# A block of adaptive LayerNorm, windowed attention and feed-forward: the up projection is moved into the next step's out projection

## The chip, the cores and the metric

The kernel runs on one core of a Trainium2 chip. The metric is the device time of one execution in microseconds (us), as the median of several runs. The profile is one further execution of the same program.

## The reference, cut to what matters

The input is x of 8 batches, 2048 rows, 512 columns, in float32. For each batch six vectors of 512 are made from the condition c (`sa, ca, ga, sb, cb, gb`).

```
h = layernorm(x) * (1 + ca) + sa
q, k, v = split(h @ w_qkv.T)            # 16 heads of 32
# a query sees the first 16 positions and the 256 positions up to its own
x = x + ga * (attention(q, k, v) @ w_out.T)
h = layernorm(x) * (1 + cb) + sb
s = h @ Win + bin                       # 64 columns: the up projection
r = relu(s[..., None] * W1 + b1)        # 16 inner values for each column
g = sum(r * W2) + b2                    # folded back to 64
x = x + gb * (g @ Wout + bout)          # the down projection
```

## The kernel before

The 16384 rows are worked through in 64 steps of 256 rows (two tiles of 128). The steps stand in a loop over the 8 batches; its body holds the 8 steps of a batch one after the other. The loop's software pipeline spreads one chunk of rows over several steps: while the attention of one chunk is computed, the q, k and v of the next one are projected, and the out projection and the feed-forward of the one before are finished.

A step has 32 slots (`SLOTS`), one for each head of each tile. In every slot TensorE, ScalarE, VectorE and GpSimd do their share of the attention. T0 to T15 are the transposes of the probabilities of two heads (L1009, line 1009 of the profile) into `pt_bank`, which ScalarE copies out (L621). tail0 to tail3 are three more transposes (L1017, L1019) into the same bank, which ScalarE copies out too (L584). Scores go to `s_bank` (L952), where VectorE takes the row maxima, which ScalarE needs for the exponentials (L558). The products of probabilities and values go to `pv_bank` (L1038, L1041); VectorE normalizes them into `ot` (L785).

Between these pieces stands the dense work, in an order written out by hand: the list `DENSE` (name, number of atoms, weight of an atom). `share_out` deals its atoms to the 32 slots by their weights, and `dense` (on TensorE) issues one atom. The names are:

- OP0 and OP1: out projection of a tile of the chunk before (L928, 4 atoms of 128x512).
- QK0 to QK3: two halves of the next chunk's q and of its k (L920, 8 atoms of 128x256 each). V1 and V2: its v (L924, 4 atoms of 128x512).
- T1a, T1b: transposes of the first LayerNorm's result, four to a half (L913), which ScalarE modulates into `ht`. T2a, T2b: the same of the second LayerNorm into `h2t`.
- UP: the up projection from `h2t` (L931, 4 atoms of 128x256). VectorE adds the bias and writes `st` (L829).
- U0 to U7 are eight ReLUs on ScalarE from `st` (L611), A0 to A7 their sums on VectorE (L795, L798).
- G folds the sum (L935); VectorE adds a bias and writes `gt` (L835). DN0 and DN1: down projection of a tile (L938, one atom of 128x512).

In the profile an atom is two MATMUL rows; the text calls these two a pair.

All dense results go to two PSUM banks, `d_bank0` and `d_bank1`. `BANKS` says which names go to which bank and in what order they pass through it. A name may start only when the name before it on its bank has been copied out (by ScalarE, or by VectorE for OP, DN, UP and G). This is counted in the semaphores `dense_ready` and `dense_free`: `item` works out from the place in `BANKS` which count stands for a name, and each engine's queue is strictly in order, so a wait holds everything behind it.

`END` holds the slot in which a name's last atom stands. From it follow the slots of the work on the other engines: `ACT_SLOTS`, `DVE_SLOTS` and `POOL_SLOTS`. The slots of the ReLUs and of their sums are given by hand (`RELU_AT`, `ACC_AT`). For the four results in `SUMS` VectorE multiplies with the gate (L789) and GpSimd adds to the residual (L500), which SP then stores and loads anew. LN1 and LN2 are the statistics of the two LayerNorms on VectorE and GpSimd, X1 and X2 their normalized rows.

After the loop an epilogue finishes the last two chunks in the order of the list `EPI`.

Of the kernel before, what the change touches and what calls it, by code (L numbers as in the profile page):

```python
# [105 lines left out]
def attention_block(nc, x, w_qkv_t, w_out_t, win, bin_, w1, b1, w2, b2, wout, bout, c_t, wmod, out):  # L106
# [14 lines left out]
    with ExitStack() as ctx:  # L121
# [208 lines left out]
        def _(sp):  # L330
# [32 lines left out]
            def step(s):  # L363
# [12 lines left out]
                if s.place() == 0:  # L376
# [38 lines left out]
        def _(pool):  # L415
# [113 lines left out]
        def _(act):  # L529
# [355 lines left out]
        def _(pe):  # L885
# [266 lines left out]
```

## Time and profile before

| | |
|---|---|
| median of 3 runs | 3866.16 us (3853.53 to 3867.83) |
| the profiled execution's own time | 3863.52 us |
| its span, first to last instruction | 3861.8 us |
| mean granted clock of TensorE | 0.991 of full speed |
| TensorE matmuls busy | 3715.6 us (96%) |
| ScalarE busy | 2397.9 us (62%) |
| VectorE busy | 2210.2 us (57%) |
| GpSimd busy | 1482.7 us (38%) |
| DMA | mean 42 GB/s |

Busy time is what an engine spent in instructions that do work. Matmuls are pipelined, so their bars overlap and their ends are modelled. The profile also tells what ended an engine's idle time before an instruction: "[1.31 <-ACT kw L550]" means that the engine had been idle for 1.31 us and that line 550 on ScalarE released it. PE is TensorE's matmuls, PEld its weight loads, ACT ScalarE, DVE VectorE, POOL GpSimd, SP the queue that issues DMAs.

### The profile page before, as it was taken

Reading aid. Unit: us, or ns where it says so; the run is one execution under the profiler, and the core shown is the slowest. Engines: PE = TensorE matmul, PEld = TensorE weight load, DVE = VectorE, ACT = ScalarE, POOL = GpSimd, SP = SyncE. Lnnn points to the kernel's source line nnn. Section 1 sums busy time; section 2 is a strip of 40 time slices with the busy share of each in tenths; the row PEclk is TensorE's granted clock in tenths of the full one; section 3 lists DMA queues with packets and bytes.
Section 4 is the critical chain, followed back from the end, with each engine's and each line's share of the span. In section 5 each row is a group of like instructions: output and inputs, shape, how many; then the busy total and the mean of one; then the engine's idle time right before and its main releaser. Section 6 shows DMA issues by size and latency. Waiting matters only on the chain.

```text
span 3861.8 us, 128502 instructions
## 1 busy us (share of the span) xinstructions
PE 3715.6 (96%) x45209; PEld 2413.1 (62%) x45209; DVE 2210.2 (57%) x7648; ACT 2397.9 (62%) x6846; POOL 1482.7 (38%) x4039
## 2 busy tenths in 40 slices
PE   8999999999999999999999999999999999999997
PEld 6666666666666666666666666666666666566664
DVE  4555565565565565555555655655655655555554
ACT  2666656666566666666666666666666666566664
POOL 3343333343343443433433433434433434334333
PEclk9999999999999999999999999999999999999998
DMA  4111111111111111111111111111111111111110
GB/s 153 43 37 35 35 52 35 35 46 35 42 45 36 35 38 49 35 35 40 40 42 35 46 35 35 52 35 35 43 44 35 41 40 35 42 46 35 35 41 28
DMA packets 103417, 161.76 MB, mean 42 GB/s; under 512 B 14081, under 2 KB 46849, under 8 KB 102738
## 3 DMA queue, kind: packets, MB, share of 16 engines
q1 hardware_dynamic: 102738, 153.05, 12.2%
q8 instruction: 385, 6.31, 0.7%
q14 instruction: 294, 2.41, 0.2%
HBM read 84.31 MB, written 34.64 MB: 31 GB/s over the span
## 4 chain that ended last, share of the span: by engine, by line
PE 91%; ACT 4%; issue 4%; ACTq 0%; POOL 0%; DMA 0%; DVE 0%; POOLq 0%; SPq 0%; DVEq 0%
PE d_bank L920 23%; PE pt_bank L1009 13%; PE d_bank L928 12%; PE s_bank L952 9%; PE d_bank L924 9%; PE pv_bank L1038 9%; PE d_bank L931 4%; PE d_bank L913 3%; PE pv_bank L1041 3%; PE d_bank L938 3%; ACT probs L558 2%; PE pt_bank L1019 1%; PE d_bank L935 1%; ACT ht L536 1%; ACT kw L550 1%
## 5 line engine op out<-in xcount | busy, mean ns | idle before, releaser
L621 ACT ACTIVATE pts<-pt_bank 128x512 f32<-128x512 f32 (+1 forms) x1024 | 594.9, 581 | 1219.0 <-PE pt_bank L1009 1207.5
L920 PE MATMUL d_bank<-ht,wqkv 128*128 128x256 f32 x4160 | 1093.8, 384 | 1.3 <-issue 1.3
L491 POOL TENSOR_SCALAR_AFFINE_SELECT pts<-pts 128x256 f32<-128x256 f32 x896 | 366.2, 409 | 1810.9 <-ACT pts L621 1810.9
L558 ACT ACTIVATE probs<-probs,negm 128x272 f32<-128x272 f32 (+1 forms) x2052 | 1035.4, 507 | 0.7 <-DVE negm L765 0.6
L747 DVE COPY_PREDICATED s_bank<-beyond,s_bank 128x512 f32<-128x512 int8 x448 | 311.9, 696 | 1152.8 <-PE s_bank L952 1152.8
L920 PEld LDWEIGHTS d_bank<-ht,wqkv 128*128 128x128 f32 x4160 | 714.3, 191 | 171.3 <-issue 84.7
L765 DVE CUSTOM_DVE_ANT_0 probs<-s_bank,mask_none 128x272 f32<-128x272 f32 x1664 | 637.3, 437 | 56.9
L1009 PEld LDWEIGHTS pt_bank<-ident,probs 128*128 128x128 f32 x3968 | 470.6, 141 | 315.7 <-issue 206.2
L1009 PE MATMUL pt_bank<-ident,probs 128*128 128x128 f32 x3968 | 619.7, 277 | 26.7 <-issue 17.9
L493 POOL TENSOR_SCALAR_AFFINE_SELECT pts<-pts 128x256 f32<-128x256 f32 x1024 | 438.3, 428 | 276.0 <-ACT pts L621 276.0
L924 PE MATMUL d_bank<-wqkv,ht 128*128 128x512 f32 x1032 | 529.8, 606 | 0.0
L928 PE MATMUL d_bank<-wo,ot 128*128 128x512 f32 x1040 | 520.2, 603 | 1.2 <-DVE tmp L789 1.2
L1038 PE MATMUL pv_bank<-pts,vring 128*32 128x128 f32 x11568 | 424.1, 275 | 0.6 <-issue 0.6
L952 PE MATMUL s_bank<-kw,qt 32*32 32x304 f32 (+1 forms) x16448 | 398.3, 411 | 1.9 <-DVE negm L765 1.9
L558 ACT ACTIVATION_READ_ACCUMULATOR probs<-probs,negm 128x1 f32 x2052 | 396.1, 193 | 0.0
L1038 PEld LDWEIGHTS pv_bank<-pts,vring 128*32 128x32 f32 x11568 | 313.4, 110 | 122.1 <-issue 96.6
L500 POOL TENSOR_TENSOR x<-tmp,x 128x512 f32<-128x512 f32 x262 | 334.2, 1286 | 81.7 <-DVE tmp L789 81.7
L611 ACT ACTIVATE relu<-st,small 128x256 f32<-128x256 f32 x512 | 289.7, 590 | 0.0
L798 DVE SCALAR_TENSOR_TENSOR acc<-relu,small,acc 128x256 f32<-128x256 f32 x462 | 224.6, 486 | 113.2 <-ACT relu L611 86.6
L952 PEld LDWEIGHTS s_bank<-kw,qt 32*32 32x32 f32 x16448 | 119.4, 103 | 254.1 <-issue 251.9
L924 PEld LDWEIGHTS d_bank<-wqkv,ht 128*128 128x128 f32 x1032 | 170.5, 190 | 128.3 <-issue 123.0
L928 PEld LDWEIGHTS d_bank<-wo,ot 128*128 128x128 f32 x1040 | 175.5, 194 | 99.7 <-issue 97.9
(100 smaller groups left out, 3791.7 us busy)
## 6 DMA issues: line engine op xcount, KB each, us to landing
xin<-in_x SPq DMA_DIRECT2D x66, 512.0 KB, 4.8
x<-in_x SPq DMA_DIRECT2D x66, 512.0 KB, 3.7
out<-x SPq DMA_DIRECT2D x66, 512.0 KB, 2.8
kw<-kw SPq DMA_DIRECT2D x64, 512.0 KB, 4.2
gab<-scr_g SPq DMA_DIRECT2D x8, 512.0 KB, 4.4
wqkv<-in_w_qkv_t SPq DMA_DIRECT2D x1, 3072.0 KB, 20.9
wo<-in_wmod SPq DMA_DIRECT2D x1, 1024.0 KB, 5.4
x<-in_wmod SPq DMA_DIRECT2D x1, 1024.0 KB, 7.6
```

What stands on the lines that cost most here:

```text
L491: pool.affine_select(out=pair[:, :, FAR, :], in_=pair[:, :, DIAG, :], compare_op=ALU.is_ge, fill=0.0, base=-1, pattern=[[0, 2], [-1, P]], ...
L493: pool.affine_select(out=pair[:, :, DIAG, :], in_=pair[:, :, DIAG, :], compare_op=ALU.is_ge, fill=0.0, base=0, pattern=[[0, 2], [1, P]], c ...
L500: pool.tensor_tensor(x2[:, o, t, :], tmp[:, i % 2, :], x2[:, o, t, :], ALU.add).then_inc(add_done, 1)
L558: act.activation(probs[:, h, lo:KEPT], probs[:, h, lo:KEPT], ACT.Exp, scale=-1.0, bias=negm[:, tile, h:h + 1], accum_out=sums[:, tile, h:h ...
L621: act.activation(pts[:, h:h + 2, lo:3, :], pt_bank[:, :].rearrange("p (a b n) -> p a b n", a=2, b=2)[:, :, lo - 1:2, :], ACT.Copy).then_in ...
L765: dve.tensor_tensor_reduce(out=probs[:, h, lo:KEPT], in0=s_bank[:, h % 4, P + lo:WIN], in1=m[:, :], scale=-1.0, scalar=3e38, op0=ALU.add, ...
L920: return pe.matmul(bk[:, gi * CH:(gi + 1) * CH], wqkv[:, k, col:col + P], ht[:, par, k, :], start=k == 0, stop=k == KD - 1)
L924: return pe.matmul(bk[:, :], ht[:, par, k, t * P:(t + 1) * P], wqkv[:, k, 2 * D:3 * D], start=k == 0, stop=k == KD - 1)
L928: return pe.matmul(bk[:, :], ot[:, t, g, :], wo[:, g, :], start=g == 0, stop=g == G - 1)
L952: ins = pe.matmul(s_bank[r * DH:(r + 1) * DH, j, start_:end], qt[rows, par, g, q0:q0 + DH], kw[par][rows, g, at + start_:at + end], start= ...
L1009: ins = pe.transpose(pt_bank[:, to:to + P], probs[:, h + a, at:at + P], ident[:, :])
L1038: pe.matmul(pv_bank[j * DH:(j + 1) * DH, cols], vring[:, (slot0 + block_) % 4, h * DH:(h + 1) * DH], pts[:, h, block_, :], start=g == 2 * ...
```

## The change

UP no longer stands at the end of the step that made its input. It stands in the next step, inside that step's OP0: two atoms of OP0, the four of UP, the other two of OP0. So the first step's UP works on a zeroed `h2t` and the epilogue gets a second UP. The ReLUs and their sums move some three slots later. G moves from the middle of QK1 into OP1, DN0 from OP1 into V1, DN1 from V1 into QK2. The list on bank 0 now has nine names and the one on bank 1 seven, with other neighbours, so the counts are worked out for each bank by itself.

```diff
-DENSE = [("OP0", 4, 86), ("QK0", 8, 43), ("QK1", 4, 43), ("G", 1, 53), ("QK1", 4, 43), ("OP1", 2, 86), ("DN0", 1, 86),
-         ("OP1", 2, 86), ("V1", 2, 86), ("DN1", 1, 86), ("V1", 2, 86), ("QK2", 4, 43), ("T1a", 1, 44), ("QK2", 4, 43),
-         ("V2", 2, 86), ("T1b", 1, 44), ("V2", 2, 86), ("QK3", 2, 43), ("T2a", 1, 44), ("QK3", 3, 43), ("T2b", 1, 44),
-         ("QK3", 3, 43), ("UP", 4, 43)]
-
-BANKS = (("OP0", "QK1", "DN0", "V1", "T1a", "V2", "T2a", "T2b"), ("QK0", "G", "OP1", "DN1", "QK2", "T1b", "QK3", "UP"))
+DENSE = [("OP0", 2, 86), ("UP", 4, 43), ("OP0", 2, 86), ("QK0", 8, 43), ("QK1", 8, 43), ("OP1", 2, 86), ("G", 1, 53),
+         ("OP1", 2, 86), ("V1", 2, 86), ("DN0", 1, 86), ("V1", 2, 86), ("QK2", 2, 43), ("DN1", 1, 86), ("QK2", 3, 43),
+         ("T1a", 1, 44), ("QK2", 3, 43), ("V2", 2, 86), ("T1b", 1, 44), ("V2", 2, 86), ("QK3", 2, 43), ("T2a", 1, 44),
+         ("QK3", 3, 43), ("T2b", 1, 44), ("QK3", 3, 43)]
+
+BANKS = (("OP0", "QK1", "G", "V1", "DN1", "T1a", "V2", "T2a", "T2b"), ("UP", "QK0", "OP1", "DN0", "QK2", "T1b", "QK3"))
...
-PER_BANK = len(BANKS[0])
+PER_BANK = tuple(len(items) for items in BANKS)
...
-RELU_AT = [0, 1, 1, 2, 3, 4, 5, 5]
-ACC_AT = [1, 2, 2, 4, 4, 5, 6, 6]
-SUMS = ("OP0", "DN0", "OP1", "DN1")
+RELU_AT = [3, 3, 4, 5, 5, 6, 7, 8]
+ACC_AT = [4, 4, 5, 6, 6, 8, 8, 9]
+SUMS = ("OP0", "OP1", "DN0", "DN1")
...
-            pool.memset(st[:, :], 0.0).then_inc(const_done, 1)
+            pool.memset(h2t[:, :, :], 0.0).then_inc(const_done, 1)
...
                     if j == 0:
-                        act.wait_ge(*s.taken("UP", 1))
+                        act.wait_ge(*s.taken("UP"))
...
                     elif name == "UP":
-                        pe.wait_ge(*s.taken("T2b"))
+                        pe.wait_ge(*s.taken("T2b", 1))
...
-        EPI = ["OP0", "G", "OP1", "DN0", "DN1", "T2a", "T2b", "UP", "G_", "DN0_", "DN1_"]
+        EPI = ["UP", "OP0", "G", "OP1", "DN0", "DN1", "T2a", "T2b", "UP_", "G_", "DN0_", "DN1_"]
...
+            def epi_up(name):
+                dve.wait_ge(*epi_ready(name))
+                bk = epi_item(name)[0]
+                dve.tensor_scalar(st[:, :], d_bank[bk][:, 0:CH], binc, None, ALU.add).then_inc(dense_free[bk], 1)
+
+            epi_up("UP")
             normalize(last, 0)
             epi_hidden(last, "G")
```

The first place is on TensorE. Before, at the end of a step: T2b (L913), the last atoms of QK3 (L920), T15 (L1009) between them, then UP (L931) on the bank of QK3 and the scores.

```order
L913 MATMUL d_bank0<-ident,xn 128x128 [waits xn_ready,dense_free0]
L913 MATMUL d_bank0<-ident,xn 128x128 x3
L920 MATMUL d_bank1<-ht,wqkv 128x256 x2
L1003 REGISTER_ALU [waits e_ready]
L1009 MATMUL pt_bank<-ident,probs 128x128 [waits pt_free]
L1009 MATMUL pt_bank<-ident,probs 128x128 x3
L920 MATMUL d_bank1<-ht,wqkv 128x256
L1053 REGISTER_ALU [waits dense_free1]
L931 MATMUL d_bank1<-h2t,win2 128x256 [waits dense_free0]
L931 MATMUL d_bank1<-h2t,win2 128x256
```

In the changed program (whose lines stand four further down) UP, now L935, comes after the first atoms of the next step's OP0 (L932) and tail0 (L1021, L1023); T1 (L1013) stands between its atoms.

```order
L932 MATMUL d_bank0<-wo,ot 128x512 [waits o_ready]
L932 MATMUL d_bank0<-wo,ot 128x512
L1018 REGISTER_ALU
L1020 REGISTER_ALU [waits pack_done,rr_ready]
L1021 MATMUL pt_bank<-ident,ppack 128x128 [waits pt_free]
L1023 MATMUL pt_bank<-ident,rrep 128x128 x2
L1053 REGISTER_ALU
L935 MATMUL d_bank1<-h2t,win2 128x256 [waits dense_free0,dense_free1]
L935 MATMUL d_bank1<-h2t,win2 128x256 x2
L1007 REGISTER_ALU [waits e_ready]
L1013 MATMUL pt_bank<-ident,probs 128x128 [waits pt_free]
L1013 MATMUL pt_bank<-ident,probs 128x128 x3
```

So T0, two atoms of OP0 and tail0 now stand between QK3 and UP.

The second place is on ScalarE, around slots 8 and 9. Before, between the copy of T4 (L621) and that of tail1 (L584) stand two exponentials (L558); QK1's copy (L546) follows.

```order
L621 ACTIVATE pts<-pt_bank 128x2x256 [waits pv_ready]
L557 REGISTER_ALU
L558 ACTIVATE probs,sums<-probs,negm 128x272 [waits m_ready]
L557 REGISTER_ALU
L558 ACTIVATE probs,sums<-probs,negm 128x272 [waits m_ready]
L582 REGISTER_ALU
L584 ACTIVATE tails<-pt_bank 128x384 [waits o_ready,pt_ready]
L603 REGISTER_ALU
L546 ACTIVATE qt<-d_bank0 128x512 [waits dense_ready0]
```

In the changed program QK0's copy (L546, from bank 1) and the last ReLU U7 (L611) stand there as well.

```order
L621 ACTIVATE pts<-pt_bank 128x2x256 [waits pv_ready]
L557 REGISTER_ALU
L558 ACTIVATE probs,sums<-probs,negm 128x272 [waits m_ready]
L603 REGISTER_ALU
L546 ACTIVATE qt<-d_bank1 128x512 [waits dense_ready1]
L610 REGISTER_ALU
L611 ACTIVATE relu<-st,small 128x256 [waits acc_done]
L557 REGISTER_ALU
L558 ACTIVATE probs,sums<-probs,negm 128x272 [waits m_ready]
L582 REGISTER_ALU
L584 ACTIVATE tails<-pt_bank 128x384 [waits o_ready,pt_ready]
```

Two pieces of work moved in ahead of the copy of the tail.

The third place is on TensorE near the end of the changed step: T2a (L917 on bank 0) and T2b on the same bank, with QK3 (L924) and T15 (L1013) between. Before, a group of scores and a group of values stood between them too.

```order
L917 MATMUL d_bank0<-ident,xn 128x128 [waits xn_ready]
L917 MATMUL d_bank0<-ident,xn 128x128 x3
L924 MATMUL d_bank1<-ht,wqkv 128x256 x2
L1007 REGISTER_ALU [waits e_ready]
L1013 MATMUL pt_bank<-ident,probs 128x128 [waits pt_free]
L1013 MATMUL pt_bank<-ident,probs 128x128 x3
L924 MATMUL d_bank1<-ht,wqkv 128x256
L1053 REGISTER_ALU
L917 MATMUL d_bank0<-ident,xn 128x128 [waits xn_ready,dense_free0]
```

So T2a and T2b have moved together.

## Rows read from the trace of the kernel before

**Rows 1.** The profile's busy times: us, share of the span, instructions.

```profile
PE 3715.6 (96%) x45209; PEld 2413.1 (62%) x45209; DVE 2210.2 (57%) x7648; ACT 2397.9 (62%) x6846; POOL 1482.7 (38%) x4039
```

**Rows 2.** Who waited for whom: us in total, times, longest.

```profile
PE d_bank L931 <- ACT kw L550: 84.0, 64, 1.3
```

**Rows 3.** Timeline of TensorE, end of a step: start, us, instruction, idle before.

```profile
2053.37 0.60 PE L1009 MATMUL pt_bank<-ident,probs 128*128 128x128 f32 x4
2053.81 0.60 PE L920 MATMUL d_bank<-ht,wqkv 128*128 128x256 f32 x2
2055.72 1.13 PE L931 MATMUL d_bank<-h2t,win 128*128 128x256 f32 x4 [1.31 <-ACT kw L550]
...
2114.45 1.13 PE L931 MATMUL d_bank<-h2t,win 128*128 128x256 f32 x4 [1.31 <-ACT kw L550]
```

**Rows 4.** Timelines of TensorE and ScalarE around T13.

```profile
2104.19 0.59 PE L920 MATMUL d_bank<-ht,wqkv 128*128 128x256 f32 x2
2104.92 0.66 PE L1009 MATMUL pt_bank<-ident,probs 128*128 128x128 f32 x4
...
2102.98 1.01 ACT L536 ACTIVATE ht<-d_bank,modt 128x256 f32<-128x256 f32 x2
...
2104.38 0.48 ACT L584 ACTIVATE tails<-pt_bank 128x384 f32<-128x384 f32 x1
```

**Rows 5.** Timeline of TensorE around tail2.

```profile
2087.61 1.02 PE L938 MATMUL d_bank<-wout,gt 65*128 65x512 f32 x2
2088.54 0.33 PE L1017 MATMUL pt_bank<-ident,ppack 128*128 128x128 f32 x1
```

**Rows 6.** Timeline of TensorE from T4 to T5.

```profile
2072.44 0.60 PE L1009 MATMUL pt_bank<-ident,probs 128*128 128x128 f32 x4
...
2074.84 1.46 PE L920 MATMUL d_bank<-ht,wqkv 128*128 128x256 f32 x6
2076.14 0.60 PE L1009 MATMUL pt_bank<-ident,probs 128*128 128x128 f32 x4
```

**Rows 7.** Timeline of ScalarE, slots 5 to 8.

```profile
2069.39 1.08 ACT L611 ACTIVATE relu<-st,small 128x256 f32<-128x256 f32 x2
2070.37 0.58 ACT L621 ACTIVATE pts<-pt_bank 128x512 f32<-128x512 f32 x1
2070.85 0.51 ACT L558 ACTIVATE probs<-probs,negm 128x272 f32<-128x272 f32 x1
...
2071.35 0.58 ACT L546 ACTIVATE qt<-d_bank 128x512 f32<-128x512 f32 x1
...
2073.16 0.60 ACT L621 ACTIVATE pts<-pt_bank 128x512 f32<-128x512 f32 x1 [0.72 <-PE pt_bank L1009]
```

**Rows 8.** Timelines of TensorE and VectorE around the second LayerNorm's statistics.

```profile
2085.48 0.80 PE L952 MATMUL s_bank<-kw,qt 32*32 32x304 f32 x32
...
2088.82 0.69 DVE L789 TENSOR_TENSOR tmp<-d_bank,gab 128x512 f32<-128x512 f32 x1
...
2091.57 0.17 DVE L682 TENSOR_SCALAR rs<-shifted 128x2 int32<-128x2 int32 x1
```

**Rows 9.** Timelines of TensorE and VectorE in the epilogue.

```profile
3816.68 3.70 PE L928 MATMUL d_bank<-wo,ot 128*128 128x512 f32 x8
3821.76 0.62 PE L935 MATMUL d_bank<-acc,fold 128*64 128x256 f32 x2 [1.38 <-DVE acc L798]
...
3850.94 1.08 PE L935 MATMUL d_bank<-acc,fold 128*64 128x256 f32 x2 [5.85 <-DVE acc L798]
...
3845.12 0.48 DVE L879 TENSOR_SCALAR st<-d_bank,small 128x256 f32<-128x256 f32 x1 [7.13 <-PE d_bank L931]
```

**Rows 10.** Waits of the DMA queue SP: us in total, times, longest.

```profile
SPq L375 <- PE s_bank L952: 1867.0, 64, 32.7
SPq L396 <- POOL x L500: 1481.6, 64, 24.6
```

**Rows 11.** Timeline of TensorE at the start of a batch, after the loop's branch.

```profile
537.38 0.43 PE L1009 MATMUL pt_bank<-ident,probs 128*128 128x128 f32 x2 [2.93 <-issue]
```

More of the change, by code:

```diff
@@ L24 @@
 GROUPS, QUADS, PAIRS = SLOTS // 4, SLOTS // 8, SLOTS // 2
-DENSE = [("OP0", 4, 86), ("QK0", 8, 43), ("QK1", 4, 43), ("G", 1, 53), ("QK1", 4, 43), ("OP1", 2, 86), ("DN0", 1, 86),
-         ("OP1", 2, 86), ("V1", 2, 86), ("DN1", 1, 86), ("V1", 2, 86), ("QK2", 4, 43), ("T1a", 1, 44), ("QK2", 4, 43),
-         ("V2", 2, 86), ("T1b", 1, 44), ("V2", 2, 86), ("QK3", 2, 43), ("T2a", 1, 44), ("QK3", 3, 43), ("T2b", 1, 44),
-         ("QK3", 3, 43), ("UP", 4, 43)]
-BANKS = (("OP0", "QK1", "DN0", "V1", "T1a", "V2", "T2a", "T2b"), ("QK0", "G", "OP1", "DN1", "QK2", "T1b", "QK3", "UP"))
-ORDER = [name for items in zip(*BANKS) for name in items]
+DENSE = [("OP0", 2, 86), ("UP", 4, 43), ("OP0", 2, 86), ("QK0", 8, 43), ("QK1", 8, 43), ("OP1", 2, 86), ("G", 1, 53),
[3 rows of a table added]
+BANKS = (("OP0", "QK1", "G", "V1", "DN1", "T1a", "V2", "T2a", "T2b"), ("UP", "QK0", "OP1", "DN0", "QK2", "T1b", "QK3"))
+ORDER = [name for items in BANKS for name in items]
 ATOMS = {name: sum(n for other, n, _ in DENSE if other == name) for name in ORDER}
-PER_BANK = len(BANKS[0])
+PER_BANK = tuple(len(items) for items in BANKS)
 PRO = (5, 4)
@@ L240, in item @@
                 bk = 0 if name in BANKS[0] else 1
-                return bk, self.n(PER_BANK, PRO[bk] + BANKS[bk].index(name) - PER_BANK * back)
+                return bk, self.n(PER_BANK[bk], PRO[bk] + BANKS[bk].index(name) - PER_BANK[bk] * back)
             def ready(self, name, back=0):
@@ L310, in attention_block @@
         ZEROED = CONST + 2
-        EPI = ["OP0", "G", "OP1", "DN0", "DN1", "T2a", "T2b", "UP", "G_", "DN0_", "DN1_"]
+        EPI = ["UP", "OP0", "G", "OP1", "DN0", "DN1", "T2a", "T2b", "UP_", "G_", "DN0_", "DN1_"]
         def epi_item(name):
             i = EPI.index(name)
-            return i % 2, PER_BANK * NC + PRO[i % 2] + i // 2
+            return i % 2, PER_BANK[i % 2] * NC + PRO[i % 2] + i // 2
         def epi_ready(name):
@@ L379, in step @@
                     row = scr_g[s.b, :, :].rearrange("a n -> (a n)").rearrange("(o n) -> o n", o=1)
-                    valued = value(s.n(PER_BANK, PRO[0]))
+                    valued = value(s.n(PER_BANK[0], PRO[0]))
                     sp.dma_start(gab[:, (s.b + 1) % 2, :, :].rearrange("p a n -> p (a n)"),
@@ L648, in _ @@
             tail(last, 0)
-            act.wait_ge(*last.taken("UP", 1))
+            act.wait_ge(*epi_taken("UP"))
             hidden(last)
@@ L654, in _ @@
                 modulate(d_bank[bk], h2t, half, SB_, CB_, NB, dense_free[bk])
-            act.wait_ge(*epi_taken("UP"))
+            act.wait_ge(*epi_taken("UP_"))
             hidden(beyond_last)
@@ L876, in _ @@
             normalized((last, 2), xn, x2[:, 1, :, :])
-            dve.wait_ge(*epi_ready("UP"))
-            bk = epi_item("UP")[0]
-            dve.tensor_scalar(st[:, :], d_bank[bk][:, 0:CH], binc, None, ALU.add).then_inc(dense_free[bk], 1)
+            epi_up("UP_")
             epi_hidden(beyond_last, "G_")
@@ L1106, in _ @@
                 elif name == "UP":
+                    pe.wait_ge(*beyond_last.taken("T2b", 2))
+                elif name == "UP_":
                     pe.wait_ge(*epi_taken("T2a"))
@@ L1115, in _ @@
                         ins = transpose_xn(bank_, "ab".index(name[2]))
-                    elif name == "UP":
+                    elif name[:2] == "UP":
                         ins = ffn_up(bank_, atom)
```

## The prediction

> **What bounds the kernel now.** I read the busy times first, then the waits, then the timeline of one ordinary step at the places where TensorE waits. TensorE is busy 96% of the span and no other engine passes 62% [rows 1]: a step is as long as TensorE's queue, plus the stretches in which that queue stands still. All times below are us.
>
> The longest such stretch is the up projection (UP, L931) waiting for ScalarE's copy of the keys out of PSUM (L550): 64 times 1.31, 84.0 in all [rows 2]. Rows 3 show it in one step. QK3's last two matmuls start at 2053.81. Matmuls of 256 columns follow each other every 0.217 (six take 1.30 from 2074.84 to 2076.14 [rows 6]), so UP could start at 2054.24; it starts at 2055.72. QK3 and UP stand on the same bank with nothing between, and ScalarE has two other things to do before that copy. The loss by starts is 1.48, not 1.31, since the idle column counts from the end of a busy bar that outlasts the issue. UP's first four instructions then take 1.13 where four at the usual pace take 1.03 (six take 1.46 [rows 6], less two at 0.217): another 0.10. So 1.58 a step.
>
> The Trainium skill (Perfetto Trace Analysis, section Identifying the Most-Contended Engine) says that matmul busy share is a poor measure of the room left, because matmuls are pipelined. By the idle column alone this term is 84 in all, by the starts 101; the trace sides with the page.
>
> A second stretch is T13, the transposes of the fourteenth pair of heads. They could start at 2104.62 (two instructions after 2104.19) and start at 2104.92, with 0.66 busy where the same four take 0.60 [rows 4, 6]: 0.36 a step. They wait for ScalarE's copy of the tail (L584, ends 2104.86), which stands behind the two modulations of T1b (1.01) [rows 4]. A third is tiny: tail2 comes 0.93 after DN1's pair where 0.87 is the pace, 0.07, with a restart like the others some 0.12 [rows 5].
>
> **What the change removes.** (1) UP's wait. UP now stands after T0, two pairs of OP0 and tail0: 0.44, 1.73 and 0.33, so 2.5 of TensorE work lie between QK3's end and UP. In rows 3 the copy freed the bank 1.48 after QK3's issue. In the new order ScalarE's row from T15's start is 0.72 until its copy begins, 0.48 copy, 0.50, T2b's modulation 1.01, 0.50: 3.2 [rows 4, 7]. TensorE has issued QK3's last matmul by 3.5, so the key copy then finds ScalarE free and frees the bank some 0.9 after that; the spare is about 1.5. UP's other wait, for T2b's modulation, ends earlier. Gain 1.58.
>
> (2) T13's wait. In the new order tail3 stands before T1b on both engines, so the tail copy no longer stands behind the modulations. From T12's start ScalarE needs 0.72 to begin its copy (2072.44 to 2073.16 [rows 6, 7]), then 0.48 copy, two exponentials of 0.50 and 0.48 for the tail: 2.7. TensorE reaches T13 after T12, V2's first three pairs, tail3 and T1b: 0.44 + 2.60 + 0.33 + 0.44 = 3.8. Gain 0.36.
>
> Together 1.94 a step.
>
> **What it adds.** (3) tail3 now follows T12 and one pair of V2, exactly what stands before tail2 (T8 and one pair): it takes over that wait, 0.12.
>
> (4) T5. The eight ReLUs move three slots later, and U7 and QK0's copy now stand between the copy of T4 and that of tail1, for which T5 waits. From T4's start ScalarE needs 0.72 + 0.48 (copy) + 0.50 + 0.50 (QK0) + 0.49 (U7) + 0.50, then 0.48 for the tail [rows 4, 7]; the signal takes 0.06 (2104.86 to 2104.92 [rows 4]): 3.73. TensorE needs T4 0.44, three QK pairs 1.30, tail1 0.33, four QK pairs 1.73: 3.80 [rows 6]. Spare 0.07: covered, but barely.
>
> (5) QK2. It follows DN0 on its bank, and VectorE reaches DN0's product only after the second LayerNorm's statistics. Today the statistics end 6.26 after the start of the scores (2085.48 to 2091.57 + 0.17), with DN1's product ahead of them (0.69 busy at 2088.82) [rows 8]. Without that, some 0.6 from start to start, they end at 5.65, and DN0's product and the signal at 6.4. TensorE needs scores 0.73 to 0.80, five pairs of 0.87, T8 and T9 0.44 each, tail2 0.33 and its wait 0.12: 6.4 to 6.5. Spare 0 to 0.1.
>
> (6) T2b now follows T2a on bank 0 with only three QK pairs and T15 between. From T14's start ScalarE needs 0.72 + 0.48 + two exponentials 1.0 + 1.01 + 0.06 = 3.27; TensorE reaches T2b after T14, T2a and T15 at 0.44 and five QK pairs at 0.43: 3.5. Spare 0.2.
>
> For (4) and (5) I take 0.04 each; bounds: 0, and 0.36 each as T13 showed. Net 1.94 - 0.12 - 0.08 = 1.74, say 1.75 a step, with bounds of 1.2 and 1.94.
>
> (7) First steps of a batch. Eight steps start with two transposes instead of four, seven of them after a branch in which TensorE issues nothing for up to 2.93 [rows 11]. They give TensorE less work to cover ScalarE's with; I take half, 0.9, bounds 0 and 1.94.
>
> (8) The epilogue gets one more UP. It starts where OP0 started, 3816.68, is done after 1.73 + 0.17, and VectorE's bias starts at 3818.7. From that bias to G took 5.82 in the later half of the epilogue (3845.12 to 3850.94), so G starts at 3824.5 and not 3821.76 [rows 9]: 2.8 lost, bounds 0 and 5. The zeroing of h2t in place of st lies in the setup under loads: 0.
>
> (9) The queues that the step moves past. The four sums go OP0, OP1, DN0, DN1, the last five slots or about 9 later, and SP's store and reload of the residual with it. SP now waits 1481.6 for that sum and then 1867.0 for the next step's scores, so 29.2 a step are spare behind the sum [rows 10]: nothing is late. POOL, busy 38% [rows 1], gets no new work; its adds stand behind the masks that the values need. The register operations that the new counts need stand in queues that run ahead: 0.
>
> **Sum.** 56 x 1.75 + 8 x 0.9 - 2.8 = 98.0 + 7.2 - 2.8 = 102.4. The profiled execution took 3863.5, so 3761; the median of the runs is 2.6 higher. I predict **3762**.
>
> **Rivals.**
> A: the tight places wait. (4), (5) and (6) have spares of 0.07, 0 to 0.1 and 0.2, and one slower wake-up on ScalarE or VectorE turns each into a wait with its restart. For it: T13 was such a chain and lost 0.36. Against: the three are sums of steady rows, and a wait at one place gives the next one slack. At 0.2 to 0.7 a step the time is 3773 to 3802, at 0.4 it is 3784.
> The Trainium skill (Perfetto Trace Analysis, section Optimizing Tensor Performance) says that independent groups should rotate through the banks, so that one's copy overlaps the next one's matmuls. The change sets more neighbours on one bank (T2a and T2b, DN1, T1a and V2). By that rule, with the 1.48 that UP lost put on T2b in each of 56 steps, the time would be 3845; the row on UP agrees with the rule where nothing stands between, and at T2b 1.74 of other matmuls do.
>
> B: the change doesn't do what it says. ScalarE now has T2b's modulation and QK3's copy close together, and OP0 (bank 0, after T2b) or UP waits for them in the new step as UP does now. That leaves 0 to 0.3 a step: 3845 to 3866. Against: T2b's modulation is over 2.7 after T15's start, by the sum in (1), and OP0 comes at 3.9, after T0; at UP the spare is 1.5.
>
> C: slower. U0 is the first ReLU, and everything behind it on ScalarE (all copies of probabilities) stands still until VectorE has written st. ScalarE reaches U0 about 2.2 after T1's start; st should be there after 1.8 (UP's last pair 1.04, the bias 0.48, two signals). A late st costs nothing up to 0.4, nor up to about 2 more, for which ScalarE waits for T2 anyway. Only beyond 4.1 does the loss exceed 1.75 a step; at 5 late (2.6 - 1.75 = 0.85 x 64) the kernel takes 3918. What speaks for it is that VectorE does UP's bias in order behind row maxima; against it, those belong to scores that are issued before the step begins.
>
> **Chances.** Forecast (3742 to 3773) 0.70; A 0.20; B 0.05; C 0.03; 0.02 for something else on the faster side. About 0.5%, 19, is what a measurement of this kernel can tell from no change. Faster 0.92 (forecast, A, the rest), same 0.05 (B), slower 0.03 (C). The range goes from 3744 (no new wait, first steps in full: 64 x 1.94 - 2.8 = 121) to 3800 (A to its end), which leaves out C, B and the worst of A.
>
> **What would show it.** Right: UP's matmuls start without idle time and from step to step 57.0 apart instead of 58.73 [rows 3]; ScalarE's copy of the tail is no longer T13's releaser; a wait of under 0.1 at tail3; T5, QK2 and T2b at the usual pace. Wrong: TensorE weight loads or matmuls at T5 wait for L584, at QK2 for VectorE's product, or at T2b for the modulation, more than 0.1 a step; idle time of ScalarE before U0; steps further apart than 57.5.

## The result, and the profile after

The changed kernel takes 3761.92 us (median of 4 runs, 3755.79 to 3769.16), the kernel before 3862.6 us in the same session. The ratio is 0.9742, with a 95% interval of 0.9711 to 0.9774. The profiled execution of the changed kernel took 3769.16 with a span of 3767.1; it is the slowest of the four and lies 7 above the median. Its granted clock of 0.991 is that of before.

First the busy times of the changed kernel, us and share of the span, then who TensorE waited for: us in total, times, longest.

```profile
PE 3703.7 (98%) x45217; PEld 2412.2 (64%) x45217; DVE 2231.7 (59%) x7649; ACT 2419.3 (64%) x6846; POOL 1508.0 (40%) x4039
```

```profile
PE pt_bank L1013 <- issue: 25.9, 7, 4.7
PE d_bank L939 <- DVE acc L798: 8.3, 2, 5.8
...
PE pt_bank L1013 <- ACT tails L584: 2.1, 8, 0.3
```

The 84.0 of UP [rows 2] are gone, and nothing of its kind has come: TensorE's share rises from 96% to 98% [rows 1]. Two entries are left that repeat: seven waits for "issue", behind the loop's branch, and eight short ones at T5.

The timeline of TensorE in the changed kernel, in order of time: the start of a batch behind the branch, then pieces of one step (the third of its batch) and of the next ones, a later batch's start, then the epilogue. UP is now L935, T0 to T15 are L1013, the tails L1021, QK L924, V L928.

```profile
519.92 1.13 PE L924 MATMUL d_bank<-ht,wqkv 128*128 128x256 f32 x4
524.89 0.68 PE L1013 MATMUL pt_bank<-ident,probs 128*128 128x128 f32 x2 [3.84 <-issue]
525.37 3.32 PE L932 MATMUL d_bank<-wo,ot 128*128 128x512 f32 x4
528.52 0.27 PE L1021 MATMUL pt_bank<-ident,ppack 128*128 128x128 f32 x1
...
2009.23 1.46 PE L935 MATMUL d_bank<-h2t,win 128*128 128x256 f32 x6
2010.53 0.60 PE L1013 MATMUL pt_bank<-ident,probs 128*128 128x128 f32 x4
...
2022.78 1.89 PE L924 MATMUL d_bank<-ht,wqkv 128*128 128x256 f32 x8
2024.51 0.60 PE L1013 MATMUL pt_bank<-ident,probs 128*128 128x128 f32 x4
...
2039.31 1.02 PE L928 MATMUL d_bank<-wqkv,ht 128*128 128x512 f32 x2
2040.23 0.70 PE L924 MATMUL d_bank<-ht,wqkv 128*128 128x256 f32 x2
...
2050.10 1.02 PE L928 MATMUL d_bank<-wqkv,ht 128*128 128x512 f32 x2
2051.03 0.33 PE L1021 MATMUL pt_bank<-ident,ppack 128*128 128x128 f32 x1
...
2052.71 1.02 PE L928 MATMUL d_bank<-wqkv,ht 128*128 128x512 f32 x2
2053.57 0.60 PE L1013 MATMUL pt_bank<-ident,probs 128*128 128x128 f32 x4
...
2066.27 1.46 PE L935 MATMUL d_bank<-h2t,win 128*128 128x256 f32 x6
...
2096.35 1.02 PE L928 MATMUL d_bank<-wqkv,ht 128*128 128x512 f32 x2
2097.21 0.64 PE L924 MATMUL d_bank<-ht,wqkv 128*128 128x256 f32 x2
...
2123.19 1.46 PE L935 MATMUL d_bank<-h2t,win 128*128 128x256 f32 x6
...
2806.88 1.92 PE L932 MATMUL d_bank<-wo,ot 128*128 128x512 f32 x4
2808.64 0.27 PE L1021 MATMUL pt_bank<-ident,ppack 128*128 128x128 f32 x1
...
3717.58 1.99 PE L935 MATMUL d_bank<-h2t,win 128*128 128x256 f32 x8
3719.41 3.60 PE L932 MATMUL d_bank<-wo,ot 128*128 128x512 f32 x8
3725.42 0.62 PE L939 MATMUL d_bank<-acc,fold 128*64 128x256 f32 x2 [2.41 <-DVE acc L798]
```

UP starts without idle time and six of its matmuls take 1.46, the usual pace [rows 3]. T13 starts 0.86 after its V2 pair, with 0.60 busy and no wait [rows 4]. tail3 comes 0.93 after its pair, which is tail2's old wait [rows 5]. T5 comes 1.73 after QK's first of eight matmuls: at pace. QK2 starts 0.92 after the V1 pair and its two take 0.70, so it waits a little. That is so in two steps of eight; in the others it starts 0.86 after the pair, as at 2097.21. From 2066.27 to 2123.19 UP follows UP after 56.92, the ordinary step; the step shown ahead of it takes 57.04.

At the branch TensorE idles 3.84 where it idled 2.93 [rows 11], and the four out projections behind it take 3.15 until the tail. At 2806.88, behind another turn of the same branch, they take 1.76. The granted clock of these two stretches (start and end, length, TensorE's busy time and instructions, granted clock, DMA) tells them apart:

```profile
525.37:528.24 2.87, 2.87 (x5) 0.50 0.02 6
2806.88:2808.64 1.76, 1.76 (x7) 1.00 0.08 19
```

After the idle time at the first branch TensorE runs at the lower of its two levels, 1.2 GHz, for some 3 us; at the other turn it stays at 2.4 GHz. In this execution the clock falls so at six of the seven branches, and in that of the kernel before at six of its seven as well.

ScalarE and VectorE at the same places of the changed kernel: the key copy, the copy of tail1 ahead of T5, and DN0's product ahead of QK2.

```profile
2006.95 0.60 ACT L550 ACTIVATE kw<-d_bank 128x512 f32<-128x512 f32 x1 [0.50 <-PE d_bank L924]
2007.47 0.60 ACT L621 ACTIVATE pts<-pt_bank 128x512 f32<-128x512 f32 x1
...
2023.90 0.48 ACT L584 ACTIVATE tails<-pt_bank 128x384 f32<-128x384 f32 x1
...
2039.20 0.17 DVE L682 TENSOR_SCALAR rs<-shifted 128x2 int32<-128x2 int32 x1
2039.48 0.69 DVE L789 TENSOR_TENSOR tmp<-d_bank,gab 128x512 f32<-128x512 f32 x1
```

The key copy ends near 2007.5, 1.7 before UP wants the bank. The copy of tail1 ends at 2024.38 and T5 starts at 2024.51, so with the signal's 0.06 the spare is the 0.07 of the prediction. DN0's product ends at 2040.17, and QK2 starts 0.06 later.

Where the 100 us came from is seen by cutting every step at the starts of its four groups of values (V0 to V3, L1038 or L1042). In ordinary steps:

| stretch | before | changed |
|---|---|---|
| V3 to the next V0 (UP) | 15.99 | 14.42 |
| V0 to V1 (T5) | 14.31 | 14.41 |
| V1 to V2 (QK2) | 14.07 | 13.98 |
| V2 to V3 (T13, tail3) | 14.36 | 14.11 |
| step | 58.73 | 56.92 |

The stretches do not hold the same atoms in the two kernels, so they compare only where the work has the same weight. V3 to V0 has gained T2a (0.44) and a pair of QK3 (0.43) and lost a pair of OP0 (0.87); V2 to V3 has lost those two and gained DN1 (0.87). Between V0 and V2 work has moved both ways (G one way, two pairs of QK the other), so these two stretches are taken together: 28.38 before, 28.39 in the changed kernel.

Counted from V3 to V3 (the first from the product that zeroes `pv_bank`, at 69.22), the 64 steps of the two profiled executions split like this: the 56 other steps take 3279.9 and 3181.6, the 8 first steps of a batch 455.2 and 455.7. What follows the last V3 takes 57.5 and 60.6 (span end 3861.8 less 3804.33; 3767.1 less 3706.52).

### The profile page after: what moved, and what is told of

It is laid out like the page before. It is cut to its first block, busy times and chain, and to the rows that moved or that the text cites. A ratio compares the mean times of both kernels' runs of the same rounds, so it can differ in the third digit from the quotient of the medians.

```text
span 3767.1 us, 130248 instructions
## 1 busy us (share of the span) xinstructions
PE 3703.7 (98%) x45217; PEld 2412.2 (64%) x45217; DVE 2231.7 (59%) x7649; ACT 2419.3 (64%) x6846; POOL 1508.0 (40%) x4039
## 4 chain that ended last, share of the span: by engine, by line
PE 97%; issue 2%; DVE 1%; ACT 0%; POOL 0%; DMA 0%; POOLq 0%; ACTq 0%; SPq 0%; DVEq 0%
PE d_bank L924 24%; PE pt_bank L1013 13%; PE d_bank L928 12%; PE d_bank L932 12%; PE s_bank L956 10%; PE pv_bank L1042 9%; PE d_bank L917 3%; PE d_bank L935 3%; PE pv_bank L1045 3%; PE d_bank L942 3%; PE pt_bank L1023 1%; PE pt_bank L1021 1%; PE d_bank L939 1%; PE s_bank L892 1%; DVE s_bank L747 0%
## 5 line engine op out<-in xcount | busy, mean ns | idle before, releaser
L621 ACT ACTIVATE pts<-pt_bank 128x512 f32<-128x512 f32 (+1 forms) x1024 | 596.9, 583 | 1089.5 <-PE pt_bank L1013 1083.1
L924 PE MATMUL d_bank<-ht,wqkv 128*128 128x256 f32 x4160 | 1104.0, 386 | 1.3 <-issue 1.3
L558 ACT ACTIVATE probs<-probs,negm 128x272 f32<-128x272 f32 (+1 forms) x2052 | 1034.6, 506 | 7.1 <-DVE negm L765 7.1
L491 POOL TENSOR_SCALAR_AFFINE_SELECT pts<-pts 128x256 f32<-128x256 f32 x896 | 370.5, 413 | 1606.2 <-ACT pts L621 1605.2
L924 PEld LDWEIGHTS d_bank<-ht,wqkv 128*128 128x128 f32 x4160 | 715.8, 190 | 246.7 <-issue 151.5
L1013 PE MATMUL pt_bank<-ident,probs 128*128 128x128 f32 x3968 | 620.1, 278 | 28.0 <-issue 25.9
L1013 PEld LDWEIGHTS pt_bank<-ident,probs 128*128 128x128 f32 x3968 | 467.6, 141 | 265.0 <-issue 206.2
L493 POOL TENSOR_SCALAR_AFFINE_SELECT pts<-pts 128x256 f32<-128x256 f32 x1024 | 456.3, 446 | 268.7 <-ACT pts L621 268.7
L928 PE MATMUL d_bank<-wqkv,ht 128*128 128x512 f32 x1032 | 534.2, 600 | 0.0
L932 PE MATMUL d_bank<-wo,ot 128*128 128x512 f32 x1040 | 521.3, 605 | 1.2 <-DVE tmp L789 1.2
L1042 PE MATMUL pv_bank<-pts,vring 128*32 128x128 f32 x11568 | 423.6, 275 | 0.9 <-issue 0.9
L558 ACT ACTIVATION_READ_ACCUMULATOR probs<-probs,negm 128x1 f32 x2052 | 394.7, 192 | 0.0
L1042 PEld LDWEIGHTS pv_bank<-pts,vring 128*32 128x32 f32 x11568 | 312.9, 110 | 122.4 <-issue 90.7
L611 ACT ACTIVATE relu<-st,small 128x256 f32<-128x256 f32 x512 | 290.4, 592 | 0.0
L798 DVE SCALAR_TENSOR_TENSOR acc<-relu,small,acc 128x256 f32<-128x256 f32 x462 | 239.7, 519 | 42.0 <-ACT relu L611 12.7
L932 PEld LDWEIGHTS d_bank<-wo,ot 128*128 128x128 f32 x1040 | 181.1, 194 | 76.8 <-issue 68.4
L1045 PE MATMUL pv_bank<-tails,vp 128*32 128x128 f32 x4112 | 214.0, 273 | 0.0
```

The costliest lines, as they stand in the source:

```text
L491: pool.affine_select(out=pair[:, :, FAR, :], in_=pair[:, :, DIAG, :], compare_op=ALU.is_ge, fill=0.0, base=-1, pattern=[[0, 2], [-1, P]], ...
L493: pool.affine_select(out=pair[:, :, DIAG, :], in_=pair[:, :, DIAG, :], compare_op=ALU.is_ge, fill=0.0, base=0, pattern=[[0, 2], [1, P]], c ...
L558: act.activation(probs[:, h, lo:KEPT], probs[:, h, lo:KEPT], ACT.Exp, scale=-1.0, bias=negm[:, tile, h:h + 1], accum_out=sums[:, tile, h:h ...
L621: act.activation(pts[:, h:h + 2, lo:3, :], pt_bank[:, :].rearrange("p (a b n) -> p a b n", a=2, b=2)[:, :, lo - 1:2, :], ACT.Copy).then_in ...
L924: return pe.matmul(bk[:, gi * CH:(gi + 1) * CH], wqkv[:, k, col:col + P], ht[:, par, k, :], start=k == 0, stop=k == KD - 1)
L928: return pe.matmul(bk[:, :], ht[:, par, k, t * P:(t + 1) * P], wqkv[:, k, 2 * D:3 * D], start=k == 0, stop=k == KD - 1)
```

## The experiments

Times are medians; the kernel before took 3860.8 to 3862.0 in these sessions. A plain "step" is an ordinary one.

**UP put back to the end of the step, the rest of the change kept.**

```diff
-DENSE = [("OP0", 2, 86), ("UP", 4, 43), ("OP0", 2, 86), ("QK0", 8, 43), ("QK1", 8, 43), ("OP1", 2, 86), ("G", 1, 53),
+DENSE = [("OP0", 4, 86), ("QK0", 8, 43), ("QK1", 8, 43), ("OP1", 2, 86), ("G", 1, 53),
...
-         ("QK3", 3, 43), ("T2b", 1, 44), ("QK3", 3, 43)]
+         ("QK3", 3, 43), ("T2b", 1, 44), ("QK3", 3, 43), ("UP", 4, 43)]
```

> The changed kernel with UP alone put back to the end of the step (behind QK3 on its bank), so the epilogue has one UP again; the sums, G, the down projections and the ReLUs keep the change's arrangement. Without UP ahead of them the places shift by a slot, T1b stands ahead of tail3 again, and VectorE reaches DN0's product ahead of LN2's statistics. Theory (the whole gain hangs on what stands between QK3 and UP): UP waits 1.3 by the idle column again in every step, T13 about 0.3, so 1.94 - 0.12 a step is given back and the epilogue's 3 us are won: 3860 to 3868, like the kernel before. Rival (the later fold, sums and ReLUs carry part of the gain by themselves): UP waits less than 1.0, or the time lies below 3845.

Measured: 3957.39, ratio to before 1.0246 [1.023, 1.0261], 96 slower than the kernel before, which neither theory held. UP's wait was back (84.0 in all), but V2 waited as well. The timelines of this run, of TensorE, ScalarE and VectorE in turn (its TensorE lines stand one lower in number: V is L927, UP L934):

```profile
2088.72 0.60 PE L923 MATMUL d_bank<-ht,wqkv 128*128 128x256 f32 x2
2089.99 1.13 PE L927 MATMUL d_bank<-wqkv,ht 128*128 128x512 f32 x2 [0.68 <-ACT ht L536]
...
2087.92 0.52 ACT L558 ACTIVATE probs<-probs,negm 128x272 f32<-128x272 f32 x1 [1.01 <-DVE negm L765]
...
2088.95 0.99 ACT L536 ACTIVATE ht<-d_bank,modt 128x256 f32<-128x256 f32 x2
...
2085.56 1.14 DVE L689 TENSOR_SCALAR xn<-x,mv,rs 128x512 f32<-128x512 f32 x2 [2.20 <-POOL rs L468]
```

Read from the bottom: without UP ahead of it OP1 ends a slot earlier, and X2, whose slot is OP1's plus five, comes too early. VectorE stands 2.20 for GpSimd's Newton steps with the row maxima behind it; ScalarE waits 1.01 for a maximum, its modulation of T1a comes late, and V2, next on that bank, waits 0.68.

**The same with X2 two slots later**, so that only UP (and T1b's place) is undone:

```diff
-                     (9, "LN1"), (13, "X1"), (aside(END["OP1"] + 2), "LN2"), (aside(END["OP1"] + 5), "X2"))
+                     (9, "LN1"), (13, "X1"), (aside(END["OP1"] + 2), "LN2"), (aside(END["OP1"] + 7), "X2"))
```

> The run with UP put back to the end of the step, mended: the normalized rows of the second LayerNorm (X2) stand two slots later on VectorE, as in the kernel before, so that VectorE does not wait for GpSimd with the row maxima behind it. Theory (the gain hangs on UP's and T1b's places, and the 95 us that the other run lost beyond the kernel before were that wait): steps of 56.92 + 1.57 for UP + 0.24 for T13 and tail3, 58.7 as in the kernel before, V2 without a wait for the modulation, 3856 to 3866. Rival 1 (T1a and V2 as neighbours on one bank are what costs): V2 still waits 0.7, 3910 or more. Rival 2 (the later sums, fold and ReLUs gain by themselves): below 3850.

Measured: 3860.66, ratio 0.9993 [0.9984, 1.0002]; the step is 58.54. V2's wait is gone, so the 96 us were X2's. V3 to V0 takes 15.99 as before and V2 to V3 takes 14.36 as before. So the change is nothing without UP's new place and the order of T1b and tail3, which give 1.62 of the 1.81 a step. The later sums and folds give 0.19 (58.73 to 58.54), 11 in the 56 other steps. The time does not show it: in the profiled execution the first steps took 7 more (462.4 against 455.2), 5.5 of them from V3 to V0, over the branch.

**UP in the next step, but right behind T0.**

```diff
-DENSE = [("OP0", 2, 86), ("UP", 4, 43), ("OP0", 2, 86), ("QK0", 8, 43), ("QK1", 8, 43), ("OP1", 2, 86), ("G", 1, 53),
+DENSE = [("UP", 4, 43), ("OP0", 4, 86), ("QK0", 8, 43), ("QK1", 8, 43), ("OP1", 2, 86), ("G", 1, 53),
```

> The changed kernel with UP ahead of all of OP0, behind T0 only; every other place but those of OP0's own atoms stays. Theory (what counts is how much of TensorE's work covers ScalarE's key copy): in the changed kernel's trace the key copy ends near 2007.47 and the first dense atom behind T0 starts at 2007.18, so UP waits some 0.35 by starts and 0.1 for the restart, 0.4 to 0.45 in 56 steps or more: 3785 to 3792. Rival 1 (any place in the next step will do, since T0 lies between): same as the changed kernel, 3762. Rival 2 (neighbours on one bank cost a full 1.5 as at the old place, as nothing but a transposition lies between): 3845 or more.

Measured: 3793.35, ratio 0.982 [0.9805, 0.9835], just above the range. Who waited, in this run:

```profile
PE d_bank L935 <- ACT kw L550: 18.3, 56, 0.3
```

The step is 57.51, 0.59 more than 56.92, over the 0.45: UP starts 0.50 late, not 0.35. The copy was taken to end where ScalarE's next bar starts, 2007.47; its own bar ends at 2007.55, and the signal comes on top. Any place in the next step will not do.

**T1b alone, in the kernel before.** The first edit missed its aim. It moves T1b behind V2's third pair, but the dealing by weights leaves it ahead of tail3, only 0.87 later.

```diff
-         ("V2", 2, 86), ("T1b", 1, 44), ("V2", 2, 86), ("QK3", 2, 43), ("T2a", 1, 44), ("QK3", 3, 43), ("T2b", 1, 44),
+         ("V2", 3, 86), ("T1b", 1, 44), ("V2", 1, 86), ("QK3", 2, 43), ("T2a", 1, 44), ("QK3", 3, 43), ("T2b", 1, 44),
```

> The kernel before with one thing of the change alone: T1b stands behind tail3 and three pairs of V2, not ahead of them, on TensorE and ScalarE. Theory: T13's wait of 0.36 a step goes and tail3 takes 0.12, net 0.24 in 64 steps, 15 us: 3845 to 3850. Rival (TensorE runs into UP's wait at the end of the step whatever was won ahead of it, since ScalarE sets that end): T13's wait goes in the trace but UP's grows by as much, 3858 to 3866.

Measured: 3883.99, ratio 1.0055 [1.0041, 1.0069], slower; the step is 59.05, 0.32 more, all of it from V2 to V3 (14.67). A T1b that ends later makes ScalarE's modulation and the copy of tail3 behind it later, and QK3 waits for the modulation too. That speaks for the chain, but does not test the order. The second edit does, from the other side:

```diff
-         ("V2", 2, 86), ("T1b", 1, 44), ("V2", 2, 86), ("QK3", 2, 43), ("T2a", 1, 44), ("QK3", 3, 43), ("T2b", 1, 44),
+         ("V2", 1, 86), ("T1b", 1, 44), ("V2", 3, 86), ("QK3", 2, 43), ("T2a", 1, 44), ("QK3", 3, 43), ("T2b", 1, 44),
```

> The kernel before with T1b one place earlier, ahead of V2's second pair and of T12, so that its modulation is done before ScalarE comes to the copy of tail3. Theory (T13's 0.36 is lost to the modulation ahead of that copy, and is won by any order that parts them): T13 at pace, steps of 58.73 - 0.36 = 58.4, 23 us less, 3838 to 3843. Rival (the end of the step takes it back, as ScalarE sets when UP may start): UP's wait grows by 0.3, 3858 to 3866.

Measured: 3832.11, ratio 0.9926 [0.9913, 0.9938], 30 less and so 6 beyond the range. The step is 58.33; V2 to V3 takes 13.95, 0.41 less. UP's wait is the same 84.0: what is won ahead of it is not taken back. In the profiled executions the 56 other steps give 22.5 of it (3279.9 to 3257.4) and the first ones 6.2 (455.2 to 449.0). Of the 6.2 some 3 are T13's; the rest goes not with the edit but with the granted clock, which stayed full behind four of the seven branches, in the kernel before behind one.

**One more ReLU ahead of T5.**

```diff
-RELU_AT = [3, 3, 4, 5, 5, 6, 7, 8]
-ACC_AT = [4, 4, 5, 6, 6, 8, 8, 9]
+RELU_AT = [3, 3, 4, 5, 5, 6, 8, 8]
+ACC_AT = [4, 4, 5, 6, 6, 8, 9, 9]
```

> The changed kernel with one more ReLU (U6, 0.49) between the copies of T4 and of tail1 on ScalarE, and its sum one slot later on VectorE. Theory (the spare there is 0.07: in the changed kernel's trace the copy of tail1 ends at 2024.38 and T5 starts at 2024.51): T5 starts 0.42 to 0.5 later in each step, 3789 to 3797. Rival (ScalarE has more room than these rows say, since it idles 0.76 behind that copy): same as the changed kernel, 3758 to 3767.

Measured: 3792.73, ratio 0.9825 [0.981, 0.9841], in the middle of the forecast. TensorE's timeline in this run:

```profile
2030.81 0.66 PE L1013 MATMUL pt_bank<-ident,probs 128*128 128x128 f32 x4 [0.25 <-ACT tails L584]
```

T5 waits, and V0 to V1 grows from 14.41 to 14.88. The changed kernel stands 0.07 from this edge.

**T2b right behind T2a on its bank.**

```diff
-         ("QK3", 3, 43), ("T2b", 1, 44), ("QK3", 3, 43)]
+         ("T2b", 1, 44), ("QK3", 6, 43)]
```

> The changed kernel with T2b directly behind T2a, on the same bank, the three QK pairs and T15 behind both. Theory (what lies between two names on one bank must cover the copy of the first): T2a's modulation ends 1.4 after T2b could start, so T2b waits 1.4 by starts and 0.1 for the restart in 56 steps or more, 3840 to 3865. Rival 1 (TensorE runs against another limit there and takes the wait back at the end of the step): below 3790. Rival 2 (ScalarE falls behind too, as the second modulation waits for T2b and T15's copy stands behind it): over 3870.

Measured: 3864.17, ratio 1.0002 [0.9993, 1.0011]: this one neighbour costs the whole gain. TensorE's timeline in this run, T2a and T2b:

```profile
2048.30 0.60 PE L917 MATMUL d_bank<-ident,xn 128*128 128x128 f32 x4
2050.21 0.65 PE L917 MATMUL d_bank<-ident,xn 128*128 128x128 f32 x4 [1.31 <-ACT h2t L536]
```

T2b could start 0.43 after T2a and starts 1.91 after it: 1.48 late, and the step is 58.44, 1.52 more. With 1.74 of other matmuls between, the changed kernel loses nothing there.

**U0 two slots earlier on ScalarE.**

```diff
-RELU_AT = [3, 3, 4, 5, 5, 6, 7, 8]
+RELU_AT = [1, 3, 4, 5, 5, 6, 7, 8]
```

> The changed kernel with U0 alone two slots earlier on ScalarE, where it must wait some 2.2 for VectorE to write st (copy of tail0 done near 2009.9, st written at 2012.08 in the changed kernel's trace). Theory (a wait at the head of ScalarE's queue costs nothing as long as ScalarE idles behind it: there it idles 1.92 ahead of T2's copy, and T1's copy is not wanted before): the wait shows in ScalarE's idle time, 64 times about 2, and the time stays, 3757 to 3767. Rival C of the prediction, at its worst (everything behind U0 is late by as much): steps 2 longer, 3860 to 3900.

Measured: 3756.87 (3753.88 to 3768.77), ratio 0.9727 [0.9712, 0.9741], no different from the changed kernel. ScalarE's waits in this run:

```profile
ACT relu L611 <- DVE st L829: 140.5, 64, 2.7
```

ScalarE stands 2.2 in every step with all its copies behind it, and every step keeps its length (56.92). That wait lies inside idle time that ScalarE has anyway: its waits for T's transposes (L621 <- L1013) fall from 1083.1 in the changed kernel to 942.3, by as much as U0 now waits.

**LN2's statistics behind DN0's product.**

```diff
-                     (9, "LN1"), (13, "X1"), (aside(END["OP1"] + 2), "LN2"), (aside(END["OP1"] + 5), "X2"))
+                     (9, "LN1"), (13, "X1"), (aside(END["OP1"] + 3), "LN2"), (aside(END["OP1"] + 5), "X2"))
```

> The changed kernel with LN2's statistics one slot later on VectorE and one later on GpSimd's share by nothing, so that DN0's product stands ahead of them. Theory (QK2 waits for DN0's product behind the statistics, about 0.06 by starts and 0.1 for the restart in each step): QK2's wait goes, 6 to 10 us, 3752 to 3756. Rival (the product would come late anyway, or the next place takes the slack over, T5 or T2a): QK2 or the next one still waits, 3758 to 3766.

Measured: 3769.11, ratio 0.9757 [0.9744, 0.9771]: no gain. QK2's wait is gone, but a new one has come:

```profile
PE d_bank L917 <- DVE tmp L789: 14.0, 8, 1.8
```

The 56 other steps win 0.09 in the mean (56.81 to 56.72; an ordinary one 0.05), 5 us. In the first step of each batch T1a waits 1.8 for DN1's product, which now stands behind the statistics with less of TensorE's work to cover it. The rows had looked like 0.16 a step for QK2 (0.06 of wait and 0.10 of longer busy time); that is so in the step shown, but in six steps of eight QK2 loses only some 0.05, so 0.09 in the mean can be won.

**The branch: two batches in the loop's body,** in the changed kernel and in the kernel before.

```diff
-            with eng.Fori(0, NB) as b:
-                p0 = eng.snap(b * (CB // 2))
+            with eng.Fori(0, NB // 2) as two:
+                for i in range(2):
+                    b = eng.snap(two * 2 + i)
+                    p0 = eng.snap(b * (CB // 2))
...
```

> The changed kernel with two batches written out in the loop's body, so that the loop branches 3 times and not 7; nothing else is moved. Theory (TensorE idles 2.8 to 4.7, 3.7 in the mean, behind each branch, and that is why the first steps of a batch gained nothing): 4 x 3.7 = 15 us less, 3744 to 3750, and the first steps without a branch are shorter by 3 or more. Rival (what is late there is work of the first step, not the branch): those steps stay as long, 3757 to 3766.

> The kernel before with two batches in the loop's body in the same way. Theory (its branches cost 2.6 in the mean, 1.1 less than those of the changed kernel, as its program has fewer register operations or meets the branch otherwise): 4 x 2.6 = 10 us less, 3850 to 3855. If a branch costs both programs the same in the end, the two kernels win the same: 15 here too, 3845 to 3849.

Measured: 3742.19, ratio 0.9692 [0.9679, 0.9704], for the changed kernel; 3845.3, ratio 0.9962 [0.995, 0.9974], for the one before. They win 20 and 15. Both win some 5 more than the theory said, and by the time alone the second run lies where the rival has it; their difference is no larger than the width of the intervals (some 5 us each way). TensorE's timeline tells more. It is shown from V3 to V3 over a batch's start that has no branch, first in the changed kernel with two batches, then in the one before with two (lines two further down, the values L1044 and L1040):

```profile
510.44 0.86 PE L1044 MATMUL pv_bank<-pts,vring 128*32 128x128 f32 x24
...
563.51 0.66 PE L1044 MATMUL pv_bank<-pts,vring 128*32 128x128 f32 x16
```

```profile
524.55 0.86 PE L1040 MATMUL pv_bank<-pts,vring 128*32 128x128 f32 x24
...
578.67 0.67 PE L1040 MATMUL pv_bank<-pts,vring 128*32 128x128 f32 x16
```

53.07 against 54.12. With the branch, the seven such steps take 58.50 in the mean in the changed kernel and 58.49 in the one before. So a branch costs 5.4 in the one and 4.4 in the other, more than its idle column (25.9 / 7 = 3.7, and 17.9 / 7 = 2.6). Most of the rest is TensorE's clock. Without its idle time, the stretch from V3 to V0 over a branch takes 13.69 at the one turn of the changed kernel where the granted clock stays full, and 15.06 to 16.57 at the six where it falls to 0.50; in the kernel before it takes 15.30, and 16.62 to 18.13. Summed over the six turns this is 10.9 in the changed kernel and 10.4 in the one before. So the clock costs both about the same, and what sets them apart is the idle time.

The idle time goes with transfers on the DMA queue q8, which the profile marks as instructions. Shown are their number, MB and share of 16 engines, first around the changed kernel's longest idle time (4.68, its second branch, from 977 to 982.2), then around the same branch of the kernel before (2.54, from 1003 to 1006).

```profile
q8 instruction: 2, 0.03, 5.4%
```

```profile
q8 instruction: 1, 0.02, 2.4%
```

In all 86 turns of a branch in these traces such a transfer of 16 KB starts within 0.7 of the start of the idle time. Where one comes, TensorE idles 2.4 to 3.7; where two come, 3.7 to 4.7. Two come at three of the seven branches of the changed kernel and at none of the kernel before.

**Both together:** two batches in the body, and LN2's statistics later in all steps but the first of a batch (`DVE_LATER` is the table with LN2 one slot later).

```diff
-                    for name in DVE_SLOTS.get(i, ()):
+                    for name in (DVE_SLOTS if s.first and s.k == 0 else DVE_LATER).get(i, ()):
```

> The run with two batches in the loop's body, and in it LN2's statistics one slot later in all steps but the first of a batch. Theory (in the run with LN2 later everywhere, the ordinary steps gained some 0.1 a step because QK2 no longer waits, and the first steps of a batch lost 1.8 each at T1a, because they have less of TensorE's work ahead of DN1's product): no wait at T1a, the 56 other steps shorter by 0.1 in the mean, 5 to 8 us less, 3734 to 3738. Rival (T1a's wait or another one comes in other steps too): 3740 to 3748.

Measured: 3736.03, ratio 0.9673 [0.9659, 0.9686], the fastest version of all. T1a's wait is not there, and the 56 other steps take 56.72 in place of 56.85.

## Why the prediction came out, step by step

The forecast of 3762 met the median, 3761.92, by luck: one term of its sum was wrong, and its last line was added up wrongly, as 3761.1 and 2.6 are 3763.7. The sum, against the profiled executions, was 98.0 + 7.2 - 2.8 = 102.4; the trace gives 98.3 - 0.5 - 3.1 = 94.7. The median met the forecast only because the profiled execution of the changed kernel took 7 more than the median.

(1) UP's wait, 1.58 a step: the stretch from V3 to V0 is 1.57 shorter at the same weight of work, and grows back by 1.57 with UP put back.

(2) and (3), T13 0.36 less tail3 0.12: V2 to V3 is 0.25 shorter; T13 by itself gives 0.41 in the kernel before.

(4) T5: the spare of 0.07 is what the trace shows. The 0.04 was not lost in ordinary steps, but T5 waits 0.26 in each of the eight first ones (2.1 in all). One more ReLU makes every step 0.47 longer there, as the same chain of rows said. V0 to V2 as a whole did not grow (28.38 and 28.39), but two terms that the sum did not have cancel in it: with UP put back it takes 28.20, 0.19 less by the later sums and folds, and the changed kernel loses this again, 0.05 of it at QK2 and the rest at places that were not tracked down.

(5) QK2: it does wait for DN0's product behind the statistics; the price is 0.09 in the mean (0.05 in an ordinary step) where 0.04 was taken, within the bounds.

(6) T2b: no wait, as the spare of 0.2 said.

(7) The first steps of a batch: this step failed. It gave 0.9 each for the cover that is there, and that part holds: without a branch the step gains 1.05 (54.12 to 53.07). But it took the branch for a fixed price, and in this execution TensorE idles 8.0 longer behind its seven branches than in the kernel before (25.9 against 17.9), 1.1 each. So 7.2 became -0.5. The size is that of one execution: with one more ReLU, which alone costs the eight first steps 4, they took 450.6 where the changed kernel's took 455.7, with 20.2 of idle time behind the branches.

(8) The epilogue: 3.1 lost where 2.8 were worked out. G starts 7.8 after UP, as in the sum (3824.5 less 3816.68). (9) TensorE shows no new wait for SP or POOL.

Rival A: none of the three tight places waits much, but two are as tight as it said: T5, as the version with one more ReLU shows, and QK2, which waits. The rule on banks that it drew on (the Trainium skill, Perfetto Trace Analysis, section Optimizing Tensor Performance) holds where nothing stands between two neighbours (1.48 at T2b) and costs nothing where 1.74 does. Rival B fell with UP's idle time. Rival C fell twice: U0 does not wait in the changed kernel, and where it was made to wait 2.2 it cost nothing, as that rival's own bound had it.

What stays open is why two transfers come at some turns and one at others. The idle time is 2.4 to 2.9 at every branch of the kernel before and of its two versions with T1b moved, and never with two transfers. In the changed kernel and its seven versions with one batch in the body it lies anywhere from 2.5 to 4.7, with two transfers at 25 of 56 turns, also with UP at the end (27.0 and 22.0 for seven), so UP's place is not the cause. With two batches in the body it is 2.5 to 3.2 in either kernel. The changed program has more register operations, for counts of nine and seven, which (9) put at 0; whether these, or the moment at which the other engines reach their own branches, make the difference was not tried. That q8 loads TensorE's own instructions is inferred from the times. The Trainium skill (Runtime: NRT & Kernel Launch, section Instruction fetch mechanics) says that a taken branch to code outside the fetched window makes the engine wait until that code has been fetched by DMA, and gives this as a reason to unroll; the transfers at every branch and the 15 to 20 us that four branches fewer gave agree.

## What to carry to other kernels

When a copy out of PSUM holds the next result on its bank, count how much of the bound engine's own work stands between the two, from rows of one step, and move the later one behind just so much: here 0.44 left 0.5 of wait, 2.5 left none, and the loss of 1.58 worked out from rows was 1.57. Then list the places that the move makes tight and price each with the same rows, since one neighbour without cover (1.5 a step) takes back the whole gain. Treat steps that differ, the first of a batch and those behind a branch, as terms of their own with rows from several turns (idle time, granted clock, instruction transfers), and look for slots that follow from a moved one (X2's) before reading an experiment.

## What was not expected of the hardware

A loop's branch cost 4.4 to 5.4 us a time, of which only 2.6 to 3.7 is idle time; most of the rest is TensorE at a granted clock of 0.50 behind it, at six turns of seven in either kernel's profiled execution. One program (LN2's statistics later) met both 2.5 and 4.7 of idle time at different turns of the same branch, the longer with two instruction transfers on q8, the shorter with one. A wait of 2.2 at the head of ScalarE's queue, 64 times (140.5 us in all), left the time the same.
